# Layer norm's gamma and beta of k and v moved behind the sum over tokens, in a graph transformer layer on one core

**Profile.** One profiled execution on the slowest core, in us unless ns is written; L12 is line 12 of the kernel. 1 busy time (PEld: TensorE's weight loads), 2 busy tenths in 40 slices (PEclk: granted clock), 3 DMA queues, 4 the chain that ended last, 5 costly groups with the idle time before them and its releaser, 6 DMA issues.

```text
span 2833.8 us, 40081 instructions
## 1 busy us (share of the span) xinstructions
PE 2187.8 (77%) x11704; PEld 1647.5 (58%) x11704; DVE 1596.9 (56%) x4689; ACT 987.0 (35%) x2211; POOL 1922.2 (68%) x1905
## 2 busy tenths in 40 slices
PE   0077777776677778989878887978878877879997
PEld 0034444443455556767656665766666655668886
DVE  5867777776357777766544653644554544552222
ACT  4612222221244444443332332332333332433332
POOL 7276767677777777777777777777777777513332
PEclk9999999999799999989989998998999998989999
DMA  9554555554466666666666666666656665536663
GB/s 336 210 164 135 150 144 149 144 147 131 142 181 182 180 208 206 205 184 196 193 190 197 192 181 200 175 180 191 200 171 178 187 186 169 167 106 176 186 180 86
DMA packets 341447, 501.89 MB, mean 177 GB/s; under 512 B 58771, under 2 KB 265219, under 8 KB 341125
## 3 DMA queue, kind: packets, MB, share of 16 engines
q0 software_dynamic: 101376, 243.85, 32.3%
q1 hardware_dynamic: 209462, 217.04, 23.9%
q10 hardware_dynamic: 30390, 38.41, 3.8%
HBM read 436.84 MB, written 66.01 MB: 177 GB/s over the span
## 4 chain that ended last, share of the span: by engine, by line
POOL 43%; PE 24%; issue 16%; DVE 8%; DMA 3%; ACT 3%; DVEq 2%; POOLq 0%; ACTq 0%; SPq 0%
POOL rows_sb L714 38%; PE bank L964 6%; PE bank L945 6%; PE bank L809 6%; POOL out_dram L740 3%; POOL acc L730 2%; DVE arena L1218 2%; PE bank L778 2%; DVEq L1201 2%; PE bank L807 2%; DMA rows_sb<-xn_scratch,src_sb 1%; DVE ss L1215 1%; DMA group_min_scratch<-gmin_cols 1%; ACT acc L1551 1%; DVE acc L1203 1%
## 5 line engine op out<-in xcount | busy, mean ns | idle before, releaser
L714 POOL DMA_INDIRECT rows_sb<-xn_scratch,src_sb x1600 | 1564.1, 978 | 584.4 <-issue 532.4
L778 PE MATMUL bank<-rows_sb,s_sb 128*48 128x256 f32 x3200 | 456.3, 434 | 289.4 <-DMA rows_sb<-xn_scratch,src_sb 272.6
L778 PEld LDWEIGHTS bank<-rows_sb,s_sb 128*48 128x48 f32 x3200 | 233.8, 137 | 439.1 <-issue 309.3
L964 PE MATMUL bank<-acc 128*128 128x256 f32 x1792 | 438.2, 389 | 9.1 <-DVE acc L1425 9.1
L945 PE MATMUL bank<-acc 128*128 128x256 f32 x1792 | 433.8, 389 | 0.0
L964 PEld LDWEIGHTS bank<-acc 128*128 128x128 f32 x1792 | 346.3, 196 | 57.5 <-issue 10.2
L945 PEld LDWEIGHTS bank<-acc 128*128 128x128 f32 x1792 | 341.7, 195 | 44.4
L740 POOL DMA_INDIRECT out_dram<-acc,sca_i x112 | 181.7, 1622 | 237.4 <-DVE acc L1436 210.0
L1659 ACT ACTIVATE acc<-bank,acc 128x256 f32<-128x256 f32 x448 | 188.0, 471 | 408.3 <-PE bank L945 408.2
L1203 DVE TENSOR_TENSOR acc<-acc,bank 128x96 f32 x416 | 106.0, 255 | 384.3 <-DVE acc L1203 158.7
L1585 ACT COPY sums<-bank 112x256 f32<-112x256 f32 x208 | 76.8, 369 | 613.7 <-PE bank L778 613.7
(11 more groups left out here) (211 smaller groups left out, 3385.5 us busy)
## 6 DMA issues: line engine op xcount, KB each, us to landing
acc<-ffn_w_in SPq DMA_DIRECT2D x112, 1024.0 KB, 6.1
rows_sb<-xn_scratch,src_sb POOLq DMA_INDIRECT x1600
arena<-xn_scratch SPq DMA_DIRECT2D x194, 128.0 KB, 3.1
xnt_scratch<-arena SPq DMA_DIRECT2D x97, 128.0 KB, 2.1
arena<-xnt_scratch SPq DMA_DIRECT2D x97, 128.0 KB
arena<-x_in SPq DMA_DIRECT2D x97, 128.0 KB
h_scratch<-arena ACTq DMA_DIRECT2D x97, 128.0 KB
out_dram<-arena ACTq DMA_DIRECT2D x97, 128.0 KB
```

The costliest lines, as they stand in the source:

```text
L714: pool.indirect_dma_start(out=rows_sb[:, c % ROW_SLOTS, :], out_offset=None, in_=xn_d, in_offset=bass.IndirectOffsetOnAxis(ap=src_sb[:, c: ...
L778: m = pe.matmul(psum[0][i * HALF:i * HALF + WIN, 0:D], s_sb[:, p % S_SLOTS, i * GROUP + j, :], early_row(c) if p < EARLY_PAIRS else rows_s ...
L964: m = pe.matmul(bank[:, i * D:(i + 1) * D], hid[:, f, i * P:(i + 1) * P], w2_sb[k % 2][:, f, :], start=f == 0 and i == 0, stop=f == FC - 1 ...
```

**Old kernel.**

| what | us |
|---|---|
| median of 3 runs (lowest to highest) | 2834.65 (2834.31 to 2837.73) |
| the profiled execution | 2835.52 |
| its span | 2833.8 |
| PE busy | 2187.8 (77%) |
| DVE busy | 1596.9 (56%) |
| ACT busy | 987.0 (35%) |
| POOL busy | 1922.2 (68%) |
| POOL L714, 1600 gathers | 1564.1 busy, 584.4 idle before them, 532.4 of it "issue" |

**Reference program.**

```python
xn = _layernorm(x)
# graph part: neighbor = segment_sum(weight * xn[src], dst), then two products, leaky, norm
# attention part:
qkv = (xn @ w_qkv + b_qkv).reshape(B, HW, HEADS, 3 * HEADC).transpose(0, 2, 1, 3)
q, k, v = jnp.split(qkv, 3, axis=-1)
k = _ln(k, kln_g, kln_b)          # (k - mean) * rsqrt(var + EPS) * gamma + beta
v = _ln(v, vln_g, vln_b)
kv = jnp.einsum('bhnd,bhne->bhde', k, v) / HW
out = jnp.einsum('bhnd,bhde->bhne', q, kv)
ret = out + bias
h = gelu(ret @ w1 + b1)
mix = h @ w2 + b2 + bias
x = x + gnn + mix
# then x = x + a top-1 mixture of 8 experts on _layernorm(x)
```

**Change tried.** Before, each tile's k and v were scaled by the reciprocal root (L1218), multiplied by gamma (L1222) and moved by beta (L1223) on VectorE. Now a tile is only scaled by the reciprocal root. With K and V the merely normalized values, the sum over tokens of (K g_k + b_k)(V g_v + b_v) needs the sums of K V, of K and of V. A column of ones behind each half of V gives the sum of K, as column 129 of the outer product, and a product of a matrix of ones with V gives the sum of V in every row. The first fold step puts gamma and beta to these sums. The k and v products take PSUM banks 2, 3 and 1 in turn in place of 2 and 3, so that tile t waits for the scaling of tile t - 3, not t - 2. ScalarE does root, square, copy in a tick, before it was square, copy, root.

```diff
@@ -28,7 +28,7 @@
 
 
 def build(nc, x, src, dst, weight, dst_grouped, gnn_w1t, gnn_b1, gnn_w2t, gnn_b2,
-          wqt_bq, wkv, bkv, kv_gamma, kv_beta, mix_w1, mix_b1, mix_w2, mix_b2,
+          wqt_bq, wkv, bkv, v_gamma, v_beta, k_scale, mix_w1, mix_b1, mix_w2, mix_b2,
           gate_w, gate_b, ffn_w1, ffn_b1, ffn_w2, ffn_b2, out, edges):
     N, D = x.shape
     H = D // P
@@ -165,14 +165,18 @@
         R1 = 5
         xb = carve(R1, D)
         xnt = carve(R1, H, P)
-        kvn = carve(2, 2 * D)
+        kvn = carve(2, 4, P + 1)
         sq = carve(2, 2 * D)
         wkv_sb = carve(H, 2 * D)
         bkv_sb = carve(2 * D)[0:2, :]
         bias2_sb = carve(D)
         bias_hi = carve(2 * D)[0:2, :]
-        gam_sb = carve(2 * D)
-        bet_sb = carve(2 * D)
+        gam_v = carve(D)
+        bet_v = carve(D)
+        k_sc = carve(2 * H)
+        gam_k, bet_k = k_sc[:, 0:H], k_sc[:, H:2 * H]
+        sum_k = carve(H)
+        spread = carve(2, H, P)
         w1m_sb = carve(H, D)
         wqt_sb = carve(H, D + 1)
         pt_sb = carve(H, D + 1)
@@ -276,7 +280,7 @@
         s_built, pair_mm, pair_copied = sem("s_built"), sem("pair_mm"), sem("pair_copied")
         pair_turned, grp_added = sem("pair_turned"), sem("grp_added")
         kv_turned, kv_copied, kv_mm, kv_squared = sem("kv_turned"), sem("kv_copied"), sem("kv_mm"), sem("kv_squared")
-        kv_summed, kv_rooted, kv_scaled, kv_normed = sem("kv_summed"), sem("kv_rooted"), sem("kv_scaled"), sem("kv_normed")
+        kv_summed, kv_rooted, kv_scaled = sem("kv_summed"), sem("kv_rooted"), sem("kv_scaled")
         kv_outer = sem("kv_outer")
         fold_kv, fold_q, fold_p, fold_w, folded = sem("fold_kv"), sem("fold_q"), sem("fold_p"), sem("fold_w"), sem("folded")
         c_h_mm, c_gelu, c_summed, c_mm, c_leaky, c_based = (
@@ -488,6 +492,11 @@
         def kv_steps(k, order):
             return [(k - s, s) for s in order if 0 <= k - s < T]
 
+        KV_BANKS = 3
+
+        def kv_bank(t):
+            return psum[(2, 3, 1)[t % KV_BANKS]]
+
         def c_steps(p, order):
             return [(enters.index(p - s), s) for s in order if p - s in enters]
 
@@ -552,7 +561,8 @@
             for b in range(max(0, NB - A_SLOTS), NB):
                 sp.wait_ge(xn_st[b % A_SLOTS], a_dma_value(b))
             for to, frm in ((wkv_sb[:, :, :], halves(wkv)), (bkv_sb, row(bkv).broadcast_to([2, 2 * D])),
-                            (gam_sb, everywhere(kv_gamma, 2 * D)), (bet_sb, everywhere(kv_beta, 2 * D))):
+                            (gam_v, everywhere(v_gamma, D)), (bet_v, everywhere(v_beta, D)),
+                            (k_sc, k_scale)):
                 sp.dma_start(to, frm).then_inc(wld, 16)
             for to, frm in ((w1m_sb, halves(mix_w1)), (wqt_sb, halves(wqt_bq)), (w2m_sb[:, :, :], halves(mix_w2)),
                             (w1g_sb[:, :, :], halves(gnn_w1t)), (w2g_sb[:, :, :], halves(gnn_w2t)),
@@ -799,20 +809,22 @@
                         m = pe.transpose(psum[4][:, h * P:h * P + r], xb[0:r, t % R1, h * P:(h + 1) * P], ident[0:r, 0:r])
                     m.then_inc(kv_turned, 1)
                 elif s == 2:
-                    kv = psum[2 + par]
+                    kv = kv_bank(t)
                     pe.wait_ge(centred, 1)
                     pe.wait_ge(kv_copied, t + 1)
-                    if t >= 2:
-                        pe.wait_ge(kv_scaled, t - 1)
+                    if t >= KV_BANKS:
+                        pe.wait_ge(kv_scaled, t - KV_BANKS + 1)
                     pe.matmul(kv[0:r, :], ones_r[:, 0:r].bitcast(F32R), bkv_hl[:, :].bitcast(F32R), start=True, stop=False)
                     for h in range(H):
                         m = pe.matmul(kv[0:r, :], xnt[:, t % R1, h, 0:r], wkv_sb[:, h, :], start=False, stop=h == H - 1)
                     m.then_inc(kv_mm, 1)
                 elif s == 5:
-                    pe.wait_ge(kv_normed, t + 1)
+                    pe.wait_ge(kv_scaled, t + 1)
                     for h in range(H):
-                        m = pe.matmul(psum[5 + h][:, 0:P], kvn[0:r, par, h * P:(h + 1) * P],
-                                      kvn[0:r, par, D + h * P:D + (h + 1) * P], start=t == 0, stop=t == T - 1)
+                        pe.matmul(psum[5 + h][:, 0:P + 1], kvn[0:r, par, h, 0:P], kvn[0:r, par, H + h, :],
+                                  start=t == 0, stop=False)
+                        m = pe.matmul(psum[5 + h][:, D:D + P], ones[0:r, :], kvn[0:r, par, H + h, 0:P],
+                                      start=False, stop=t == T - 1)
                     m.then_inc(kv_outer, 1)
 
             def fold_step(i):
@@ -1122,7 +1134,8 @@
 
             def centre_weights():
 
-                dve.wait_ge(wld, 64)
+                dve.wait_ge(wld, 16 * 5)
+                link(dve.memset(kvn[:, :, :, P:P + 1], 1.0))
                 for w, s in [(wkv_sb[:, h, :], wsum[:, h, :]) for h in range(H)] + [(bkv_sb, wsum[0:2, 0, :])]:
                     link(dve.tensor_reduce(s, by_head(w), AX.X, ALU.add))
                     link(dve.tensor_single_scalar(s, s, 1.0 / HEADC, ALU.mult))
@@ -1210,17 +1223,16 @@
                     dve.wait_ge(kv_squared, t + 1)
                     dve.tensor_reduce(ss[0:r, par, :], by_head(sq[0:r, par, :]), AX.X, ALU.add).then_inc(kv_summed, 1)
                 elif s == 4:
-                    kv = psum[2 + par]
+                    kv = kv_bank(t)
                     dve.wait_ge(kv_rooted, t + 1)
                     link(dve.reciprocal(ss[0:r, par, :], ss[0:r, par, :]))
                     if t >= 2:
                         dve.wait_ge(kv_outer, t - 1)
-                    dve.tensor_tensor(by_head(kvn[0:r, par, :]), by_head(kv[0:r, :]),
-                                      ss[0:r, par, :].unsqueeze(2).broadcast_to([r, 2 * HEADS, HEADC]), ALU.mult
-                                      ).then_inc(kv_scaled, 1)
-                    dve.wait_ge(kv_scaled, t + 1)
-                    link(dve.tensor_tensor(kvn[0:r, par, :], kvn[0:r, par, :], gam_sb[0:r, :], ALU.mult))
-                    dve.tensor_tensor(kvn[0:r, par, :], kvn[0:r, par, :], bet_sb[0:r, :], ALU.add).then_inc(kv_normed, 1)
+                    heads = [r, 2 * H, P // HEADC, HEADC]
+                    dve.tensor_tensor(kvn[0:r, par, :, 0:P].rearrange("p a (b c) -> p a b c", c=HEADC),
+                                      kv[0:r, :].rearrange("p (a b c) -> p a b c", a=2 * H, c=HEADC),
+                                      ss[0:r, par, :].rearrange("p (a b) -> p a b", a=2 * H).unsqueeze(3).broadcast_to(heads),
+                                      ALU.mult).then_inc(kv_scaled, 1)
 
             def fold_step(i):
                 if i == 0:
@@ -1228,10 +1240,20 @@
                     dve.wait_ge(kv_outer, T)
                     last = (H - 1, P // HEADC - 1)
                     for h in range(H):
+                        gam, bet = gam_v[:, h * P:(h + 1) * P], bet_v[:, h * P:(h + 1) * P]
+                        scaled, moved = spread[:, 0, h, :], spread[:, 1, h, :]
+                        link(dve.tensor_copy(sum_k[:, h:h + 1], psum[5 + h][:, P:P + 1]))
+                        link(dve.tensor_tensor(scaled, psum[5 + h][:, 0:P], gam, ALU.mult))
+                        link(dve.scalar_tensor_tensor(scaled, bet, sum_k[:, h:h + 1], scaled, ALU.mult, ALU.add))
+                        link(dve.tensor_scalar(scaled, scaled, gam_k[:, h:h + 1], 1.0 / N, ALU.mult, ALU.mult))
+                        link(dve.tensor_tensor(moved, psum[5 + h][:, D:D + P], gam, ALU.mult))
+                        link(dve.tensor_single_scalar(moved, moved, 1.0 / N, ALU.mult))
+                        link(dve.tensor_tensor(moved, moved, bet, ALU.add))
+                        link(dve.scalar_tensor_tensor(scaled, moved, bet_k[:, h:h + 1], scaled, ALU.mult, ALU.add))
                         for q in range(P // HEADC):
                             a, b = q * HEADC, (q + 1) * HEADC
-                            dve.tensor_single_scalar(kv_bd[a:b, h, a:b], psum[5 + h][a:b, a:b], 1.0 / N, ALU.mult
-                                                     ).then_inc(fold_kv if (h, q) == last else dve_seq, 1)
+                            dve.tensor_copy(kv_bd[a:b, h, a:b], scaled[a:b, a:b]
+                                            ).then_inc(fold_kv if (h, q) == last else dve_seq, 1)
                             links[0] += (h, q) != last
                 elif i == 1:
                     dve.wait_ge(fold_q, 1)
@@ -1597,7 +1619,7 @@
                     act.wait_ge(kv_mm, t + 1)
                     if t >= 2:
                         act.wait_ge(kv_summed, t - 1)
-                    act.activation(sq[0:r, par, :], psum[2 + par][0:r, :], ACT.Square).then_inc(kv_squared, 1)
+                    act.activation(sq[0:r, par, :], kv_bank(t)[0:r, :], ACT.Square).then_inc(kv_squared, 1)
                 elif s == 3:
                     act.wait_ge(kv_summed, t + 1)
```

(10 more changed lines are left out.)

**Predicted.** GpSimd's gathers were taken to bound the k and v stage after the change, with TensorE just under. The 37 us gain, 7.8% of about 470 us, was cut to 35 us for TensorE's waits, giving 2799 us, range 2789 to 2815.

**Effect.** Run time went down by 1.6%.

| | median us | lowest to highest | runs |
|---|---|---|---|
| before | 2837.85 | 2834.31 to 2840.72 | 8 |
| after | 2792.88 | 2790.82 to 2794.47 | 8 |

The ratio is 0.9843, with a 95% interval of 0.9832 to 0.9854: 45.0 us less, 1.6%.

What follows compares the result with a forecast made beforehand.

Steps and rivals of the forecast that it cites:

- the pace was a loop through the product's bank: k and v stage: next product waits for the bank freed by VectorE's scaling of two tiles before, 1.18 us a tile.
- the scaling stood behind the gamma, beta and reduction of the tile before: VectorE, k and v stage: scaling queues behind the last tile's work; the change removes two passes of 0.69 us a tile.
- TensorE's added work: k and v stage: four more matmul instructions with weight loads a tile, about 0.5 us, bringing TensorE from 3.8 to 4.3 us.
- the stage would run at the gathers' pace: k and v stage: GpSimd sets the pace at 4.54 us a tile, saving 7.8% of about 470 us, 37 us.
- waits of TensorE's own: k and v stage: TensorE near its limit may leave part of the gain behind, so 35 us was taken, not 37.
- the fold's added operations hide: Fold: sixteen more small operations, some 5 us, should hide behind the three places that GpSimd is ahead.
- the gain lasts to the end: After the k and v stage: later places are paced by the same gathers, so the gain should last.
- The risk of a lower TensorE clock: k and v stage: at clock 0.75 TensorE takes 5.7 us a tile, about 2903 us; slower by over 0.2% had chance 0.03.

**Why the time was in the range and one step of the reason was not.**

The main cause: the gain comes from opening a loop between TensorE, ScalarE and VectorE, not from the work that VectorE lost. Before, each tile's product (2.2 us), the square of it (0.60), a copy, the root of the tile before (0.32), its reciprocal (0.25) and scaling (0.69) ran in series in a tick of 4.46 us, because ScalarE's program had the root behind the square and the product waited for that scaling's bank. TensorE fell so far behind that GpSimd, whose gathers pace the kernel, waited 51.6 us for free row buffers. In a tick with neighbour products the scaling stood behind VectorE's additions of neighbour sums instead of behind the root, and such a tick took 5.72 us with or without the two passes. The third bank alone took the kernel from 2836.4 to 2799.5 us, ScalarE's order alone to 2801.2 us, both together to 2800.1 us. Gamma and beta on the sums alone gave 2832.5 us.

Step by step:

- **That the pace was a loop through the product's bank: right.** The product waited 82.6 us in 350 us for the scaling, and waits no more.
- **That the scaling stood behind the gamma, beta and reduction of the tile before: wrong.** This was the step that failed. VectorE waited another 1.43 us for the root after them. With the two passes removed alone, that wait grew to 2.88 us and the tick stayed at 4.46 us. The order of ScalarE, to which the forecast gave no term, was by itself worth 35.2 us. The sum came out because other parts of the change opened the loop, one of which the forecast also named: the third bank. For this step that was luck: the same reading of the loop would have promised most of the 35 us to the two passes alone, and they gave 3.9 us.
- **TensorE's added work, about 0.5 us a tile: right.** The outer products take 1.06 us where they took 0.61, 0.45 us more. TensorE's time a tile without its waits for rows was forecast at 4.3 us and is (300 - 27.1) / 66 = 4.1 us, below the 4.54 us of the gathers' pace, so it did not become the limit.
- **That the stage would run at the gathers' pace: right, a little undersized.** The forecast was 35 us, measured 45.0 us, a gain 10 us larger but inside the range. It took GpSimd's share of busy time at full pace as 0.756, from one stretch of 40 us, against 0.697 in the stage, over 470 us. In the stage after it is 0.762, and the stage was 496 us long before; (1 - 0.697 / 0.762) x 496 = 42 us. It also took off 2 us for waits of TensorE's own, and these cost almost nothing: GpSimd's wait for products fell by 45.5 us, from 51.6 to 6.1.
- **What VectorE's lost passes give: not in the forecast.** They shorten the gathers. A gather that starts while VectorE runs an operation with both inputs in SBUF often waits until that operation ends, and takes 1.0 to 1.5 us in place of 0.95. Without the passes GpSimd was busy 5.7 us less on its 1600 gathers than with the third bank alone, and the whole change is about 7 us faster than that kernel (ratios to the kernel before 0.9843 and 0.9867, whose intervals just overlap; against the kernel with the third bank and ScalarE's order, 0.9874, they stand apart). That the gathers wait for these operations rests on the traces of four kernels, in which all 129 long gathers ended 0.82 to 0.84 us after such an operation; that this is all that the passes give is not shown, since no run was made that moves only such an operation.
- **That the fold's added operations hide: right.** The sixteen small operations that bring gamma and beta to the sums were forecast at 5 us and take 5.1 us, in a first fold step of 7.5 us on VectorE (622.83 to 630.28 us). GpSimd waits only 0.9 us for products between 550 and 760 us.
- **That the gain lasts to the end: right.** The gathers were 44.1 us ahead of before near the end of the stage, and the last one 43.6 us.
- **The risk of a lower TensorE clock: did not come.** The granted clock between 400 and 500 us is 1.00, 2.4 GHz, with TensorE busy 91% of the time, and 0.99 over the whole stage.

Rows of the view of who waited for whom, 300 to 600 us (us in total, times, longest), first of the kernel with gamma and beta on the sums alone, then of the kernel after. L1625 is the root, L1228 its reciprocal, L1232 the scaling, L817 the product, L788 the neighbour products, L724 the gathers:

```profile
DVE ss L1228 <- ACT ss L1625: 95.0, 33, 2.9
...
PE bank L817 <- DVE arena L1232: 43.4, 60, 1.1
POOL rows_sb L724 <- PE bank L788: 41.4, 25, 4.9
```

```profile
POOL rows_sb L724 <- issue: 71.3, 234, 0.3
```

With the passes gone but the loop closed, VectorE waits 95.0 us for roots and GpSimd 41.4 us for products; in the kernel after, what is left before the gathers is the issue time between them.

**What to carry to other kernels.**

When an engine waits in a loop, follow the loop once around in the timeline before counting what a removed operation is worth: where the engine then waits for another one, the removed operation turns into waiting, here 1.45 us a tile for 3.9 us in all. An in-order engine that has a ready small operation behind one that must wait was here as good a place to open the loop as one more buffer, and cost a line. What is saved off the path may still pay through a shared resource: look at whether the pacing engine's own instructions got shorter.

**What the runs showed of the hardware.**

GpSimd's gathers of 128 rows took 0.95 us, but often 1.0 to 1.5 us when they started while VectorE ran an operation with two SBUF inputs: 50 of 81 that started so with gamma and beta on every tile and the third bank, none of the other 139. Of the 879 gathers between 300 and 588 us in four kernels 129 were long. Every one of these started during such an operation and ended 0.82 to 0.84 us after it ended, and no gather was lengthened by an operation that only began after it.

The wait goes the other way too, but only at a gather's start: when the gather began within 0.05 us after such an operation began, it took its 0.95 us and the operation took longer (0.62 us in place of 0.56 in the selection, 14 cases with the third bank alone).

The gathers are spaced by about 0.30 us of "issue" in which nothing that the profile shows is waited for, 533 us over the 1600 (0.33 in the mean). It was nearly the same in every kernel that did not make GpSimd wait, 530 to 535 us, so it is part of their pace, (229.4 + 71.3) / 235 = 1.28 us in the stage of the kernel after.
